# A gate that chooses experts and places tokens for four tiles at a time instead of two

**Profile.** One profiled execution on the slowest core, in us unless ns is written; L12 is line 12 of the kernel. 1 busy time (PEld: TensorE's weight loads), 2 busy tenths in 40 slices (PEclk: granted clock), 3 DMA queues, 4 the chain that ended last, 5 costly groups with the idle time before them and its releaser, 6 DMA issues. The chain is left out here.

```text
span 1862.0 us, 36835 instructions
## 1 busy us (share of the span) xinstructions
PE 1572.8 (84%) x11106; PEld 1176.5 (63%) x11107; DVE 1179.6 (63%) x4518; ACT 971.4 (52%) x2000; POOL 951.6 (51%) x998
## 2 busy tenths in 40 slices
PE   0118999999999796959999999976888839999996
PEld 0105666666656696846656566655777738899895
DVE  5668888788878477932234344428689865666663
ACT  0555555555545455832344322227888837766773
POOL 6657777777777000047777777722133232343432
PEclk9999999999999897979999999989999969999998
DMA  9355555566665201458899999937500021111110
GB/s 314 99 156 201 200 202 198 204 209 208 209 208 197 71 0 32 148 195 290 297 306 340 322 340 338 314 110 233 212 35 32 31 75 36 48 47 46 48 47 16
DMA packets 156179, 307.82 MB, mean 165 GB/s; under 512 B 29491, under 2 KB 111109, under 8 KB 148254
## 3 DMA queue, kind: packets, MB, share of 16 engines
q1 hardware_dynamic: 107250, 192.05, 29.7%
q0 software_dynamic: 42464, 107.94, 18.5%
q10 hardware_dynamic: 6348, 6.40, 1.1%
HBM read 214.10 MB, written 99.54 MB: 168 GB/s over the span
## 5 line engine op out<-in xcount | busy, mean ns | idle before, releaser
L1079 POOL DMA_INDIRECT grows<-table_dram,gsrc x697 | 676.5, 971 | 335.6 <-issue 314.4
L1003 PE MATMUL ps<-table,adj 128*128 128x512 f16 x2793 | 696.5, 381 | 5.7 <-PEq L1370 5.7
L1003 PEld LDWEIGHTS ps<-table,adj 128*128 128x128 f16 x2793 | 383.1, 142 | 166.4 <-issue 11.8
L1032 ACT ACTIVATE adj<-ps 128x490 f16<-128x490 f32 (+1 forms) x390 | 223.8, 574 | 193.0 <-PE ps L936 189.0
L1797 ACT ACTIVATE hf<-ps,b1f,unscale 128x256 f32<-128x256 f32 (+1 forms) x424 | 233.9, 563 | 118.3 <-PE ps L1768 95.7
L1768 PE MATMUL ps<-xt_hi,fw_parts 128*128 128x256 f16 (+1 forms) x1696 | 256.7, 275 | 5.6 <-DVE xt_lo L1811 5.3
L789 DVE TENSOR_SCALAR oh_r<-iota_r,keyrem 128x128 f16<-128x128 f16 x780 | 215.7, 279 | 38.5 <-PE ps L936 34.1
L790 DVE TENSOR_SCALAR oh_k<-iota_k,keyrem 128x246 f16<-128x246 f16 x780 | 237.0, 308 | 0.0
L1829 DVE SCALAR_TENSOR_TENSOR h_lo<-hf,beta,h_hi 128x256 f16<-128x256 f32 (+1 forms) x424 | 190.0, 481 | 70.1 <-ACT h_hi L1792 64.4
L951 PE MATMUL ps<-grows,oh_g 128*128 128x512 f16 x697 | 173.8, 384 | 25.0 <-DMA grows<-table_dram,gsrc 24.9
L1768 PEld LDWEIGHTS ps<-xt_hi,fw_parts 128*128 128x128 f16 x1696 | 163.1, 99 | 26.5 <-DVE xt_lo L1811 5.4
(11 more groups left out here) (334 smaller groups left out, 2216.8 us busy)
## 6 DMA issues: line engine op xcount, KB each, us to landing
adj_dram<-adj SPq DMA_DIRECT2D x30, 1568.0 KB
adj<-adj_dram SPq DMA_DIRECT2D x30, 1568.0 KB, 8.8
cv_raw<-fwd SPq DMA_DIRECT2D x64, 256.0 KB, 5.4
table_dram<-table SPq DMA_DIRECT2D x14, 896.0 KB, 4.2
grows<-table_dram,gsrc POOLq DMA_INDIRECT x697, 3.8
wd_dram<-cv_parts SPq DMA_DIRECT2D x32, 256.0 KB, 4.8
wd<-wd_dram SPq DMA_DIRECT2D x4, 2048.0 KB, 16.5
in_rows<-sorted_rows SPq DMA_DIRECT2D x56, 129.5 KB
```

Of the source, the lines that this page charges most:

```text
L1003: last = pe.matmul(acc, adj[:, :, c], table[:, c, :], start=c == 0, stop=c == NT - 1)
L1032: act.activation(m.adj[:, q % 3, d0:d0 + wide, :].rearrange("r d c -> r (d c)"), m.ps[:, n % 3, 0:wide * NT], ACT.Copy).then_inc(a.s_adj, 1)
L1079: pool.indirect_dma_start(m.grows[:, n % GR, j, :], None, m.table_dram, bass.IndirectOffsetOnAxis(ap=m.gsrc[:, g, part * BT + j:part * BT ...
```

**Timings so far.**

| what | value |
|---|---|
| median time of three runs | 1867.34 us |
| time of the profiled execution | 1863.9 us |
| its span in the profile | 1862.0 us |
| TensorE busy (matmul) | 1572.8 us, 84% of the span |
| VectorE busy | 1179.6 us, 63% |
| ScalarE busy | 971.4 us, 52% |
| mean of one h_lo in the gate (VectorE, L1829) | 477 ns |
| mean of one xt_lo in the gate (VectorE, L1811) | 671 ns |

**Reference program.**

```python
N, C, HID, E = 6250, 256, 1024, 8
x = x + gnn(layernorm(x), edges)              # the part before the gate
xf = layernorm(x)                             # 6250 x 256
H = gelu(xf @ W1 + b1, approximate=False)     # 6250 x 1024
probs = softmax(H @ Wg + bg, axis=-1)         # 6250 x 8
assign = argmax(probs, axis=-1)
out = zeros_like(xf)
for e in range(8):
    y = H @ Wd[e] + bd[e]
    sel = (assign == e)[:, None]
    out = out + where(sel, probs[:, e:e + 1] * y, 0.0)
x = x + out
```

**Change tried.**

`choose`, `ranks` and `place` take four tiles (a quad, number k) where they took two, so that each runs about half as often. A choice runs in odd steps behind h = 2, a placement in even steps behind h = 0, and the ranks in even steps behind h = 4. The logits of a quad lie in two PSUM banks, so its first two operations are issued twice, once for each bank; the prefix sums of four tiles take more matmuls. The hardware loop's body has four pairs, and thirteen steps are written out instead of seven. GpSimd scatters eight steps behind its copies instead of six.

```diff
@@ -1858,11 +1858,11 @@
     take = Place(m, m.gw.next)
     tri, ones16 = take("tri", [P, P], F16), take("ones16", [P, P], F16)
     prio, run = take("prio", [P, NEXP], F32), take("run", [P, NEXP], F32)
-    lg, mx = take("lg", [P, NT + 1, NEXP], F32), take("mx", [P, 2], F32)
-    now = take("now", [P, 2, NEXP], F32)
-    sc, best = take("sc", [P, 2, NEXP], F32), take("best", [P, 2], F32)
-    oh, ohf = take("oh", [P, 2, 2, NEXP], F16), take("ohf", [P, 2, 2, NEXP], F32)
-    rk, slotf, slot = take("rk", [P, 2, NEXP], F32), take("slotf", [P, 2], F32), take("slot", [P, NT], I32)
+    lg, mx = take("lg", [P, NT, NEXP], F32), take("mx", [P, 4], F32)
+    now = take("now", [P, 4, NEXP], F32)
+    sc, best = take("sc", [P, 4, NEXP], F32), take("best", [P, 4], F32)
+    oh, ohf = take("oh", [P, 2, 4, NEXP], F16), take("ohf", [P, 2, 4, NEXP], F32)
+    rk, slotf, slot = take("rk", [P, 4, NEXP], F32), take("slotf", [P, 4], F32), take("slot", [P, NT], I32)
     valid = take("valid", [P, 1], F32)
     padi, prow = take("padi", [1, NEXP], I32), take("prow", [P, RW], F32)
     probT = take("probT", [NT, P], F32)
@@ -1886,15 +1886,18 @@
     LB, RB = (5, 7), 6
     tiles = lambda i: 1 if i == NPAIR else 2
 
+    NQUAD = -(-NT // 4)
+    assert NT % 4 == 1 and NPAIR % 4 == 0
+
     def steps(eng, step):
 
-        for i in range(4):
-            step(eng, i, i % 2, i)
-        with eng.Fori(2, NPAIR // 2 - 1) as k:
-            step(eng, 2 * k, 0, None)
-            step(eng, 2 * k + 1, 1, None)
-        for i in range(NPAIR - 2, NPAIR + 1):
-            step(eng, i, i % 2, i)
+        for i in range(8):
+            step(eng, i, i // 2, i % 4, i)
+        with eng.Fori(2, NPAIR // 4 - 1) as k:
+            for q in range(4):
+                step(eng, 4 * k + q, 2 * k + q // 2, q, None)
+        for i in range(NPAIR - 4, NPAIR + 1):
+            step(eng, i, i // 2, i % 4, i)
 
     with nc.Block() as block:
         @block.sync
@@ -1932,7 +1935,7 @@
                 pool.iota(t[:, :], [[REG, NEXP]], base=0, channel_multiplier=0, allow_small_or_imprecise_dtypes=True).then_inc(s_const, 1)
             pool.iota(tv[:, :], [[1, 64]], base=0, channel_multiplier=0, allow_small_or_imprecise_dtypes=True).then_inc(s_const, 1)
             pool.wait_ge(s_const, 8)
-            LATE = 6
+            LATE = 8
             for i in range(NPAIR + 1 + LATE):
                 if i <= NPAIR:
                     n = tiles(i)
@@ -1940,7 +1943,7 @@
                         pool.wait_ge(u.tr, i - 1)
                     pool.tensor_copy(stage[:, i % 2, 0:n, :], rows[:, 2 * i:2 * i + n, 0:C]).then_inc(s_stage, 1)
                 if i >= LATE:
-                    pool.wait_ge(s_slot, i - LATE + 1)
+                    pool.wait_ge(s_slot, (i - LATE) // 2 + 1)
                     for t in range(2 * (i - LATE), 2 * (i - LATE) + tiles(i - LATE)):
                         n = P if t < NT - 1 else LAST
                         pool.indirect_dma_start(m.sorted_rows, bass.IndirectOffsetOnAxis(ap=slot[:n, t:t + 1], axis=0),
@@ -1962,31 +1965,32 @@
                                              start=n == 0 and k == 0, stop=n == 1 and k == KH - 1)
                 last.then_inc(u.done, 1)
 
-            def ranks(pe, i, par, ntile, n):
-
-                pe.wait_ge(s_oh, i + 1)
-                if n is None or n > 3:
-                    pe.wait_ge(s_slot, i)
-                pe.matmul(m.ps[:, RB, 0:NEXP], tri[:, :], oh[:, par, 0, :], start=True, stop=True)
-                if ntile == 2:
-                    pe.matmul(m.ps[:, RB, NEXP:2 * NEXP], tri[:, :], oh[:, par, 1, :], start=True, stop=False)
-                    pe.matmul(m.ps[:, RB, NEXP:2 * NEXP], ones16[:, :], oh[:, par, 0, :], start=False, stop=True)
+            def ranks(pe, k, par, ntile, n):
+
+                pe.wait_ge(s_oh, k + 1)
+                if n is None or n >= 6:
+                    pe.wait_ge(s_slot, k)
                 for j in range(ntile):
-                    last = pe.matmul(m.ps[:, RB, 2 * NEXP:3 * NEXP], ones16[:, :], oh[:, par, j, :], start=j == 0, stop=j == ntile - 1)
+                    pe.matmul(m.ps[:, RB, j * NEXP:(j + 1) * NEXP], tri[:, :], oh[:, par, j, :], start=True, stop=j == 0)
+                    for b in range(j):
+                        pe.matmul(m.ps[:, RB, j * NEXP:(j + 1) * NEXP], ones16[:, :], oh[:, par, b, :], start=False, stop=b == j - 1)
+                for j in range(ntile):
+                    last = pe.matmul(m.ps[:, RB, 4 * NEXP:5 * NEXP], ones16[:, :], oh[:, par, j, :], start=j == 0, stop=j == ntile - 1)
                 last.then_inc(s_rk, 1)
 
             def transpose(i, par, ntile):
                 pe.wait_ge(s_stage, i + 1)
                 pe_transpose(pe, m, u, i, lambda j, k: stage[:, par, j, k * P:(k + 1) * P], ntile)
 
-            def step(pe, i, par, n):
+            def step(pe, i, k, q, n):
                 nxt = 0 if n == NPAIR else 1 if n == NPAIR - 1 else 2
+                par = q % 2
 
                 between = {}
                 if nxt:
                     between[1] = lambda: transpose(i + 1, 1 - par, nxt)
-                if n is None or n >= 3:
-                    between[4] = lambda: ranks(pe, i - 3, 1 - par, 2, n)
+                if par == 0 and (n is None or n >= 4):
+                    between[4] = lambda: ranks(pe, k - 2, q // 2, 4, n)
                 pe_hidden(pe, m, u, i, par, 1 if n == NPAIR else 2, between)
                 if n is None or n >= 1:
                     logits(pe, i - 1, 1 - par, 2)
@@ -1994,8 +1998,8 @@
             transpose(0, 0, 2)
             steps(pe, step)
             logits(pe, NPAIR, 0, 1)
-            for i in range(NPAIR - 2, NPAIR + 1):
-                ranks(pe, i, i % 2, tiles(i), i)
+            ranks(pe, NQUAD - 2, NQUAD % 2, 4, NPAIR)
+            ranks(pe, NQUAD - 1, (NQUAD - 1) % 2, 1, NPAIR)
             pe.wait_ge(s_prob, 1)
             pe.transpose(m.ps[:NT, 3, 0:P], m.probs[:, :], m.id32[:, :]).then_inc(s_probT, 1)
 
@@ -2004,11 +2008,11 @@
             act.sem_inc(u.gelu, UB)
             act_xt(act, m, u, 0, 0, 2)
 
-            def step(act, i, par, n):
+            def step(act, i, k, q, n):
                 nxt = 0 if n == NPAIR else 1 if n == NPAIR - 1 else 2
-                act_hidden(act, m, u, i, par, 1 if n == NPAIR else 2, nxt)
+                act_hidden(act, m, u, i, q % 2, 1 if n == NPAIR else 2, nxt)
             steps(act, step)
-            act.wait_ge(s_oh, NPAIR + 1)
+            act.wait_ge(s_oh, NQUAD)
             act.activation(lg[:, 0:NT, :], lg[:, 0:NT, :], ACT.Exp).then_inc(s_ex, 1)
 
         @block.vector
@@ -2019,58 +2023,69 @@
             link(dve.memset(ones16[:, :], 1.0))
             dve.wait_ge(s_const, 8)
 
-            def choose(dve, i, par, ntile):
+            def choose(dve, k, par, ntile):
 
                 t = slice(0, ntile)
+                banks = range(min(2, ntile))
+                each = min(2, ntile)
 
                 def lk(ins, n):
                     ins.then_inc(s_choose, 1)
-                    dve.wait_ge(s_choose, i * 7 + n)
-                dve.wait_ge(u.done, i + 3)
-                ps = m.ps[:, LB[par], 0:16 * ntile].rearrange("p (t e) -> p t e", e=16)
+                    return lambda: dve.wait_ge(s_choose, k * 9 + n)
+                dve.wait_ge(u.done, 2 * k + (3 if ntile == 1 else 4))
                 l = now[:, t, :]
-                lk(dve.scalar_tensor_tensor(l, ps[:, :, 0:NEXP], m.inv_g[:, 0:1], bg[:, :].unsqueeze(1).to_broadcast([P, ntile, NEXP]), ALU.mult, ALU.add), 1)
-                lk(dve.scalar_tensor_tensor(l, ps[:, :, NEXP:], m.inv_g[:, 0:1], l, ALU.mult, ALU.add), 2)
-                lk(dve.tensor_reduce(mx[:, t], l, AX.X, ALU.max), 3)
-                lk(dve.tensor_tensor(l, l, mx[:, t].unsqueeze(2).to_broadcast([P, ntile, NEXP]), ALU.subtract), 4)
-                dve.sem_inc(s_lgfree, 1)
-                dve.tensor_copy(lg[:, bass.ds(2 * i, ntile), :], l)
-                lk(dve.scalar_tensor_tensor(sc[:, t, :], l, 0.0, prio[:, :].unsqueeze(1).to_broadcast([P, ntile, NEXP]), ALU.is_equal, ALU.mult), 5)
-                lk(dve.tensor_reduce(best[:, t], sc[:, t, :], AX.X, ALU.max), 6)
-                lk(dve.tensor_tensor(ohf[:, par, t, :], sc[:, t, :], best[:, t].unsqueeze(2).to_broadcast([P, ntile, NEXP]), ALU.is_equal), 7)
+                of = lambda b: (now[:, 2 * b:2 * b + each, :], m.ps[:, LB[b], 0:16 * each].rearrange("p (t e) -> p t e", e=16))
+                for b in banks:
+                    part, ps = of(b)
+                    done = lk(dve.scalar_tensor_tensor(part, ps[:, :, 0:NEXP], m.inv_g[:, 0:1], bg[:, :].unsqueeze(1).to_broadcast([P, each, NEXP]), ALU.mult, ALU.add), 1 + b)
+                done()
+                for b in banks:
+                    part, ps = of(b)
+                    done = lk(dve.scalar_tensor_tensor(part, ps[:, :, NEXP:], m.inv_g[:, 0:1], part, ALU.mult, ALU.add), len(banks) + 1 + b)
+                done()
+                n = 2 * len(banks)
```

(39 more changed lines are left out.)

**Outcome.** About level: a run takes 0.3% more time than it did.

| kernel | median | range | runs |
|---|---|---|---|
| before | 1866.44 us | 1863.85 to 1868.66 | 20 |
| after | 1871.48 us | 1867.76 to 1876.72 | 20 |

The kernel became slower: the ratio is 1.003, with a 95% interval of 1.0022 to 1.0037. The profiled execution after has a span of 1867.1 us. The spread of its runs is also wider, 9.0 us against 4.8 (17 other runs of the kernel before, taken with the experiments, spread over 7.0 us).

A forecast was written before the change was run, and what follows sets the result against it. VectorE was taken to pace the gate. Two steps at 15.7 us against 16.1, times 12, save 5 us; less register work saves about 1, the tail adds about 0.5: 5.5 us less, 1862 us, range 1853 to 1870.

The forecast's parts named there:

- lose 30 us of work: VectorE in the gate: choices and placements of four tiles save 2.6 us in two steps, 30 us over the gate.
- a choice of 2.7 us: VectorE, odd step: choosing for four tiles takes about 2.7 us, against 2.1 for two, with two more 0.25 us reads.
- an odd step last 8.7 us: Gate, odd step: after 4.3 us come h_lo 0.5, choice 2.7, h_lo 0.5, xt_lo 0.7; next step starts after 8.7 us.
- an even step would come down to 7.0 us: Gate, even step: with the placement alone it falls to TensorE's 6.8 us and a little waiting, say 7.0.
- the last one: Gate, from step lengths to time: two steps 15.7 us against 16.1, times 12, is 5 us less.
- idle for nearly 2 us: TensorE, odd step: it waits nearly 2 us for xt_lo, which now stands behind the choice on VectorE.
- 4.3 us, as summed: Gate, odd step: ScalarE's h_hi of group 2, needed before the choice, ends 4.3 us after the step's first matmul.
- The rival that was named: Gate, even step: backlog of four h_lo delays the placement; 8.05 us beside odd 8.7, 1875 us; any slower outcome 0.17.
- The 1848 us for a hidden xt_lo: Gate: if the delayed xt_lo is hidden, VectorE's saving shows and time is near 1848 us; no separate chance given.
- 2.6 was forecast: VectorE in the gate: choice and placement of four tiles cut its work by about 2.6 us in two steps.
- 1 was forecast: Gate loop: six more pairs written out instead of looped save register work in the choice, about 1 us.
- 0.5 was forecast: Tail: one placement less but a longer choice, about +0.5 us.

**Why the time went up where a gain was forecast.**

**What was forecast.** That VectorE, which set the pace, would lose 30 us of work; that most of it would not reach the end, since a choice of 2.7 us would now stand ahead of xt_lo and make an odd step last 8.7 us; that an even step would come down to 7.0 us; in all 15.7 us for two steps against 16.1 and 5.5 us less for the kernel, 1862 us. Measured: 1871.48 us against 1866.44, ratio 1.003 (1.0022 to 1.0037).

**The main cause of the measured outcome is TensorE's clock.** In the kernel after, an odd step ends with a short wait at the logits, 32 matmuls of 16 columns, and 1.2 us of idling before xt_lo comes. Behind that thin stretch the granted clock fell to 0.5 for 3.4 us in seven of ten odd steps; in the kernel before it stayed at 1.0 through the same part. Filling the idle time with 12 wide matmuls that compute nothing, and changing nothing else, kept the clock at 1.0 and brought the kernel to 1861.69 us, 9.8 us below the kernel after and 5.0 us below the kernel before (ratio 0.9974, 0.9963 to 0.9984). The fall of the clock thus took 9.8 us and turned a gain of 5 us into a loss of 5 us. The steps say the same: the seven even steps with a fall took 60.7 us together, and the same seven 51.2 us with the gap filled, 9.5 us less, while the odd steps between them took 8.0 to 8.3 us without the filling and 8.2 to 8.3 us with it. From 1419 to 1490 us the fall came in every pair of steps.

**The step that failed** is the last one, from TensorE's wait to the time. The forecast had TensorE "idle for nearly 2 us" in every odd step and charged this wait at its own length, with the steps behind it at full speed; the clock had no term. The wait itself was 1.5 us (0.33 at the logits and 1.18 for xt_lo), less than forecast, but even steps behind it ran partly at 1.2 GHz and took 8.5 to 9.0 us in place of 7.3 to 7.4. That is the 9.5 to 9.8 us that the sum lacks.

**What held, and what came out by luck.** TensorE lost its time before at the ranks, which waited for VectorE's placement: 25.2 us between 1340 and 1500 us, 0.7 us after the change and 4.2 us with the gap filled. The part of an odd step up to the high part before the choice lasted 4.3 us, as summed. Two steps at full clock took 15.7 us, the forecast figure, and the kernel with the gap filled 1861.69 us against the forecast 1862. But that sum is right through two errors that cancel. The odd step was forecast at 8.7 us and took 8.3, since the choice took 2.35 us and not 2.7; the even step was forecast at 7.0 us and took 7.3 to 7.4, of which 0.3 to 0.4 us is the ranks' wait for the placement. The two steps before took 16.2 us, not 16.1.

**Why the same idle time may have been harmless before.** The kernel before idled nearly as long, 1.1 to 1.4 us in a step, but between groups of wide matmuls, in front of the ranks. From 1430.6 to 1432.0 us it was busy for 0.06 us, with a full clock before and behind:

```profile
1429.00:1430.60 1.60, 1.51 (x14) 1.10 (x12) 1.56 (x5) 1.38 (x4) 0.00 (x0) 1.00 0.00 0
1430.60:1432.00 1.40, 0.06 (x3) 0.09 (x4) 1.15 (x7) 1.40 (x4) 0.00 (x0) 1.00 0.00 0
1432.00:1435.00 3.00, 3.00 (x55) 2.73 (x55) 2.86 (x9) 2.16 (x5) 2.58 (x3) 1.00 0.16 59
```

The change moved the idling to the logits, where narrow matmuls and two waits make one thin stretch of about 2.4 us. Moving the choice of two tiles in front of xt_lo, in the kernel before and with nothing else changed, also brought half-clock stretches, 12 of them, and 1897 us; there the wait had grown to 1.8 or 1.9 us and the step by 1.0 us even at full clock, because placement and choice then stood in one step. So the runs show that filling the gap keeps the clock; that the narrow matmuls beside it matter, and not only the length of the thin stretch, is argued and was not tried by itself. The Trainium skill says in "TensorE: Matmul & The Clock Gate", under "A second HAM failure mode: psum-queue depth-cycling", that a kernel can micro-idle between groups of matmuls often enough for the clock to go back and forth between half and full rate. This trace agrees in kind: the granted clock went from 1.0 to 0.5 and back seven times, beside gaps of 1.2 us. The gaps here are waits for xt_lo.

**The rival that was named** was an even step that stays at 8.05 us because its placement comes late, 1875 us. The time came out near that, for another reason: the ranks waited 0.7 us in all from 1340 to 1500 us, and with the gap filled, where the clock stayed full, 4.2 us; even steps then took 7.3 to 7.4 us. The placement does come late, but by 0.3 to 0.4 us a step. The 1848 us for a hidden xt_lo did not come about either: TensorE waited 10.7 us for it.

**Smaller terms.** Choosing for four tiles took 2.35 us in place of 2.7, since the reads of the two banks follow each other without a wait. The choice and the placement of four tiles took 2.35 and 1.07 us, so VectorE's chains lost about 2.9 us in two steps where 2.6 was forecast; its busy time, which leaves out the gaps in the chains, fell by 17.5 us in all. The loop of four pairs with thirteen steps written out, put alone into the kernel before, gave 1864.22 us against 1866.67 (ratio 0.9988, 0.9979 to 0.9998), some 2 us where 1 was forecast. The tail from the last xt_lo to the experts' first transposes took 36.7 us against 35.3, so it lost 1.4 us where 0.5 was forecast. The gate from its second to its last xt_lo took 185.4 us against 182.0; these 3.4 and 1.4 us make 4.8 of the 5.1 us between the two profiled spans, and the medians differ by 5.0.

**What stays open.** How many falls an unprofiled run has is not known. Runs of the kernel after spread over 9.0 us, those before over 4.8 and, in a second series, 7.0; a changing number of falls would do that, but this is only argued. Three of ten odd steps ended without a fall behind them, two of them with the same wait of 1.19 us, busy 1.0 us of 2.5 like a stretch that was followed by one; what decides between them is open. With the choice two groups earlier in the odd step the kernel took 1858.08 us with a full clock although TensorE still idled 1.3 us beside the logits; there the wait in front of the logits was missing and two steps took 15.3 us, but why the clock held was not tried.

**What to carry to other kernels.**

Before a change moves TensorE's idle time, look at what stands beside the new place: a wait that joins other waits and narrow matmuls to one thin stretch may cost the clock of what follows, which no sum of busy times and waits shows. When the waits of an engine fell and the time rose, compare the granted clock and the busy time of the same matmuls first; filling the gap with matmuls that compute nothing is a quick test of it. And a batched chain of small instructions is better not placed in front of the one result that the next step waits for: here that cost 1.0 to 1.2 us of TensorE's time in every odd step, even at full clock.

**What was not expected of the hardware.**

- Twelve additional 128x256 matmuls per odd step made the kernel 9.8 us faster, since the clock stayed at 2.4 GHz.
- The clock's falls settled into the rhythm of the steps: from 1419 to 1490 us five falls followed each other at distances of 17.1 us, and two steps took 17.0 us on average there, where they took 15.7 without falls.
- Thin stretches of TensorE that look the same in the trace were followed by a fall in one odd step and by a full clock in another.
